# GpSimd waits for the copied keys ahead of the gathers of group 3, and for the copied values ahead of those of group 6

**Profile.** How to read it: one execution, slowest core, us unless ns; L and a number is a source line. 1 busy time by engine, 2 the same in 40 slices (tenths; PEclk the granted TensorE clock), 3 DMA queues, 4 the chain that set the end, 5 groups by cost and what they waited for, 6 DMA issues and landing times. The chain is left out here.

```text
span 1184.8 us, 18797 instructions
## 1 busy us (share of the span) xinstructions
PE 963.2 (81%) x5226; PEld 829.5 (70%) x5227; DVE 493.3 (42%) x1357; ACT 400.5 (34%) x1107; POOL 558.0 (47%) x574
## 2 busy tenths in 40 slices
PE   6917778788879788676677675599999999999995
PEld 5807556566657567565565563599899999999995
DVE  5607645557536556555546566711111111111110
ACT  4504322223323322432433332433333333333331
POOL 2270566666666666666666620423333333333332
PEclk8967787777786778777777687799999999999998
DMA  6331333434444434434443423956655656566561
GB/s 194 105 106 56 107 109 108 126 108 126 123 129 122 123 107 138 128 108 131 116 133 107 131 65 123 325 162 182 176 179 176 177 174 181 177 177 178 176 177 20
DMA packets 73069, 164.84 MB, mean 139 GB/s; under 512 B 11152, under 2 KB 40485, under 8 KB 72883
## 3 DMA queue, kind: packets, MB, share of 16 engines
q0 software_dynamic: 30336, 69.57, 23.7%
q1 hardware_dynamic: 42115, 94.07, 23.3%
q10 hardware_dynamic: 560, 0.52, 0.1%
HBM read 147.00 MB, written 17.12 MB: 139 GB/s over the span
## 5 line engine op out<-in xcount | busy, mean ns | idle before, releaser
L561 POOL DMA_INDIRECT gathered<-h_table,src_row x416 | 399.1, 959 | 246.9 <-issue 116.7
L881 PE MATMUL bank<-gathered,one_hot 128*128 128x260 f32 x832 | 280.1, 492 | 13.4 <-issue 8.2
L824 PEld LDWEIGHTS bank<-adc,w_sb 128*128 128x128 f32 x832 | 135.7, 240 | 154.0 <-issue 147.8
L881 PEld LDWEIGHTS bank<-gathered,one_hot 128*128 128x128 f32 x832 | 195.7, 247 | 63.9 <-issue 29.0
L824 PE MATMUL bank<-adc,w_sb 128*128 x832 | 132.5, 287 | 123.8 <-ACT w_sb L658 105.3
L1669 ACT ACTIVATE hiddenT<-bank,b_slot 128x128 f32<-128x128 f32 x432 | 123.5, 369 | 252.6 <-PE bank L1704 252.6
L1704 PEld LDWEIGHTS bank<-xgT,acc 128*128 128x128 f32 x1728 | 203.6, 194 | 2.7
L1647 POOL DMA_INDIRECT out<-y,add_index x54 | 86.0, 1593 | 253.0 <-DVE y L1759 125.2
L1704 PE MATMUL bank<-xgT,acc 128*128 128x128 f32 x1728 | 203.8, 277 | 0.0
L1722 PE MATMUL bank<-w_sb,hiddenT 128*128 x864 | 197.0, 381 | 0.0
L1722 PEld LDWEIGHTS bank<-w_sb,hiddenT 128*128 128x128 f32 x864 | 159.9, 190 | 22.1 <-issue 1.6
(11 more groups left out here) (238 smaller groups left out, 693.5 us busy)
## 6 DMA issues: line engine op xcount, KB each, us to landing
acc<-in_L_ffn_W SPq DMA_DIRECT2D x54, 1024.0 KB, 6.5
w_sb<-key_table SPq DMA_DIRECT2D x26, 512.0 KB
w_sb<-in_L_ffn_W SPq DMA_DIRECT2D x8, 1024.0 KB, 11.9
gathered<-h_table,src_row POOLq DMA_INDIRECT x416
h_table<-acc SPq DMA_DIRECT2D x25, 130.0 KB, 2.0
out<-w_sb SPq DMA_DIRECT2D x5, 512.0 KB
xn_table<-w_sb SPq DMA_DIRECT2D x5, 512.0 KB
xs<-in_x SPq DMA_DIRECT2D x3, 640.0 KB, 10.7
```

The costliest lines, as they stand in the source:

```text
L561: pool.indirect_dma_start(gathered[:, r, j, :], None, h_table, bass.IndirectOffsetOnAxis(ap=src_row[:, t:t + 1], axis=0)).then_inc(gather_ ...
L824: mm = pe.matmul(ad_bank[r % ADS][:, j * 2 * HEADS:(j + 1) * 2 * HEADS], one_hotT[:, r % 2, j, :], flat(adc[:, bass.ds(k, 1), :]), start=T ...
L881: mm = pe.matmul(sum_bank[r % SUMS][:, 0:ROW], one_hot[:, r, j, :], gathered[:, r, j, :], start=(j == 0), stop=(j == G - 1))
```

**Timings so far.**

| what | us |
|---|---|
| median of three runs | 1196.14 |
| lowest and highest run | 1193.37, 1200.58 |
| the profiled execution, its own time | 1186.68 |
| its span, first to last instruction | 1184.8 |

**Reference program.**

```python
edge_index = jnp.stack([src, dst])
xn = _layernorm(x, axis=-1)
x = x + gnn(xn, edge_index, ...) + mix(xn[None], ...)[0]
x = x + ffn(_layernorm(x, axis=-1)[None], ...)[0]

# gnn: h = xn @ W, four heads
logits = leaky(a_src[src] + a_dst[dst])          # slope 0.2
alpha = softmax over the edges of one target (logits)
out = relu(segment_sum(alpha[:, :, None] * h[src], dst) + bias)

# mix: q, k, v from one product; softmax of the keys over all nodes
k = softmax(k, axis=nodes)
context = einsum('bhld,bhle->bhde', k, v)
out = (context applied to q) @ W_out + b_out

# ffn: two of eight experts for each node, gelu between W1 and W2
```

**Patch.** Two waits are added to GpSimd's loop over the groups, behind the wait for a free ring slot and ahead of the group's four gathers: ahead of group 3 until all seven key groups are copied, ahead of group 6 until all seven value groups are.

```diff
                             pool.wait_ge(summed, c * NGRP + s + 1)
                             pool.sem_inc(waited, 1)
+                            if s == 3:
+                                pool.wait_ge(k_copied, KGRP)
+                            if s == 6:
+                                pool.wait_ge(v_copied, KGRP)
                             for j in range(G):
                                 t = s * G + j
                                 pool.indirect_dma_start(gathered[:, r, j, :], None, h_table,
```

**Outcome.** The kernel now needs 0.93% less time.

The kernel with the two waits took **1183.62 us** (median of 20 executions, 1180.05 to 1194.95) against 1195.97 us of the kernel before (20 executions, 1190.10 to 1203.04): a ratio of 0.9907 (95% interval 0.9887 to 0.9926); the two medians lie 12.4 us apart. Timed twice more it gave 0.9919 (0.9880 to 0.9958) and 0.9915 (0.9892 to 0.9938). The profiled execution took 1192.24 us, the profiled one before 1186.68 us, and single executions of either kernel scatter by over 10 us. So the gain is read from the stages of the traces and from the medians, not from the ends of these two traces. Lines behind the change are numbered four higher than before: the gather is L565, the key copy L614, the value copy L619.

A forecast was written before the change was run, and what follows sets the result against it. Half the span is the edge loop with GpSimd's gathers; ahead of it, gathers hold TensorE's completions in the set-up. First logits at 107.3 instead of 117.36 us give 1196.14 - 10.1 = 1186.0 us, range 1179 to 1196.5 us.

The forecast's parts named there:

- Held counts: TensorE's completions are mostly held while GpSimd's gathers run and come out 1.4 to 2.3 us after a run ends.
- The first wait: Set-up, ahead of group 3: twelve gathers end at 66.58 us, keys copied at 69.3 us, 24 us earlier than 93.3.
- The value stage: Set-up: third value group held until 87.0 us, then 6.75 us; values copied at 93.8 us, bounds 92.0 and 100.1.
- the lower bound: Value copies: if the fourth value group is ready too, 1.78 us come off and values are copied at 92.0 us.
- The second wait: Ahead of group 6: eight gathers from 94.65 to 104.7 us; context due at 99.9, held to 106.5; first logits 107.3.
- From the first logits to group 8: Loop start: 7.05 us from VectorE's first logits to group 8's first gather, as before, putting that gather near 114 us.
- The gain: First logits at 107.3 instead of 117.36 us, 10.1 us earlier, carried over to the whole kernel's time.
- 571 us as before: Edge loop, from group 8's first gather to the end of the last gather: length unchanged at 571 us.
- The slower rival: Edge loop pauses more often, each further pause costing 2.1 us; from eight the kernel is slower, 1202.8 us; chance 0.08.
- The rule: Skill text speaking against the change: TensorE never waits at SBUF, a DMA contends with no engine, so pausing gives TensorE nothing.

The follow-up runs named there:

- all gathers late: Against the kernel before, GpSimd waits once, for all copied values ahead of group 0, and no later; 1198.80 us against 1197.66, ratio 1.0002.

**Why the prediction was right.**

**Held counts: right** in kind, by the run with all gathers late; the distance from a run's end to the release, put at 1.4 to 2.3 us, reaches 5 us in other traces, and counts slip through later in a run than its first 5 us. The first wait was predicted to end with keys copied at 69.3 us; they were copied at 70.47, with the first gather 1.07 us later than in the trace before.

**The value stage** was put at 93.8 us between 92.0 and 100.1; it was 93.49, and that it came so near is in part luck. The sum had the third value group wait until the second run was out, at 87.0 us, and took the 6.75 us from its copy to the end of the last. But the third copy got through in mid-run, at 81.90 us (79.30 and 81.68 in the other two traces of the change), and it was the fourth that was held, to 87.63, 1.9 us behind the run. From there the sum would have been the lower bound, 92.0 us; it is 93.49 because the release came 0.6 us later than 87.0 and because the stretch from the fourth copy's start to the last one's end took 5.86 us instead of 4.97.

**The second wait.** GpSimd's own step from the last copy to the next gather was put at 0.85 us, from the loop; it was 0.26 and 0.27 us. The context was due at 99.9 us; its record ends at 101.38, since TensorE was granted 0.76 of its clock for it (7.83 us) where it had 1.00 before (6.04 us). That costs nothing, as its count was held to 105.25 us (forecast: 106.5). First logits: 106.06 us (forecast 107.3).

**From the first logits to group 8** the forecast took 7.05 us as before; it was 8.59 us. The first sum itself is not the reason: its matmuls took 3.67 us at a granted clock of 0.50, and 3.47 us at 0.55 before. It starts later behind the logits, 4.13 us instead of 2.79. With the context's count the count of TensorE's first spread attention terms was held too: their matmuls are recorded as ended at 103.26 us, and ScalarE, which waits for them, goes on at 105.42. So 16 matmuls of that kind (3.58 us at a granted clock of 0.50) were still to do ahead of the first sum; before, where no gather ran, 8 were left (1.87 us at 0.50), in this row of the trace before:

```profile
117.97 1.87 PE L824 MATMUL bank<-adc,w_sb 128*128 x8 [0.68 <-ACT w_sb L658]
```

So held counts reach past the first logits, which the forecast left out; the 1.5 us cancel with the 1.2 us that the logits came early: group 8 at 114.65 us, forecast "near 114".

**The gain.** 10.1 us were predicted from one trace; the medians lie 12.4, 11.0 and 10.1 us apart. The mean of three traces a side gives 11.5 us at group 8, as the trace of the prediction had the kernel before at 124.4 us and its third one at 127.5. The forecast for the profiled execution, 1176.6 us, did not come true: it took 1192.24 us, as its loop was 6.5 us longer and the stretch from the last gather to the first read_index 7.9 us longer than in the trace before.

**"571 us as before" was too sure.** The loop of the same kernel takes 570.8 to 579.0 us. The slower rival priced a further pause at 2.1 us. The first trace of the change has six more pauses than that of before, and its loop is 6.5 us longer, which looks like the rival; but the kernel before does the same by itself (49 pauses, 579.0 us), and 31 pauses give the longest loop of all. A fixed price for a pause, which that rival rests on, is not borne out: 49 pauses go with loops of 575.0 and 579.0 us, 43 with 575.3, and pauses after shorter runs are shorter.

**The rule.** The Trainium skill (SBUF — State Buffer, section "Who interferes with whom") says of SBUF that a DMA contends with no engine. The runs do not bear that out for when TensorE's counts come: the last value copy ends at 73.0 us without gathers beside the keys and values and at 107.8 to 111.2 us with them, which end at about 92 us. They do not show by which path the gathers do it; TensorE's next matmuls do start meanwhile, though strung out (last section). The Trainium skill (Perfetto Trace Analysis, section "Tensor Engine Instruction (MATMUL, LD_WEIGHTS)") says that the end of a TensorE row is estimated and that the count is pushed only when PSUM has acknowledged the writes; that agrees with rows whose end and whose count lie 33 us apart, and leaves open which of the two is held.

**What to carry to other kernels.**

Where an engine waits for a matmul whose record ended long ago, look at what GpSimd issues between the record's end and the wait's end: a long run of indirect gathers that nobody needs yet holds most of TensorE's counts, here until 1.4 to 5.3 us behind the run. Issue such gathers only as far ahead as they are needed, and let each link of a chain through TensorE that is on the path fall into a pause of its own; a pause moved to an earlier place gains nothing when the next link falls into the next run. Read a gain of 1% in such a loop from where the stage ends in several traces, not from one execution: a single one scatters by 10 us.

**What the runs showed of the hardware that was not expected.**

In the rows read, only TensorE's counts are held; those of VectorE and ScalarE pass beside gathers. In the trace after, VectorE's key maximum ends at 72.60 us (71.58 + 1.02) and TensorE's transpose starts on it at 72.66 us, beside gathers that run from 70.73 to 85.75 us. In the run with the keys' wait alone, ScalarE's copy ends at 80.21 us and TensorE goes on at 80.26, also beside gathers:

```profile
79.61 0.60 ACT L617 ACTIVATE w_sb<-bank 128x512 f32<-128x512 f32 x1 [3.16 <-PE bank L777]
...
80.26 2.05 PE L777 MATMUL bank<-w_sb,xnT 128*128 128x128 f32 x16 [0.35 <-ACT w_sb L617]
```

TensorE's own next matmuls are drawn out as well. The 16 matmuls of the first value group, between which the program has no wait, are the last of one unbroken run that ends at 61.33 us in the run with all gathers late (first row). In the trace of the kernel before they come in eight pieces from 59.7 to 67.68 us, with idle times of up to 1.70 us between them that the profile ties to nothing (second row), at a granted clock of 0.84:

```profile
51.69 9.64 PE L777 MATMUL bank<-w_sb,xnT 128*128 128x128 f32 x84
...
67.08 0.60 PE L775 MATMUL bank<-w_sb,xnT 128*128 128x128 f32 x2 [1.70 <-issue]
```

As a matmul's end is modelled from its start, the traces do not tell whether only its count is late or the matmul itself.

And gathers of 16 bytes a row hold the counts as gathers of 1040 bytes do: the last key copy ends at 82.5 us beside them, at 75.6 to 96.0 us beside the full ones and at 59.9 us without either; the first value copy starts at 97.0 us beside either and at 61.4 us without, 5.3 and 5.0 us behind the run's end, where the prediction knew of 1.4 to 2.3.
